# Three FFN stages merged into one program, the next stage's first rows and weights readied in the last batch

## The edit

The three stages share one set of FFN buffers and semaphores and one block, so that no engine waits for the others between them. The last batch of stage A loads and normalises the first rows of stage B, turns them between its last products, and splits stage B's first weights; its own outputs and last convolution pieces are worked off in the first batch of stage B. The last batch of stage B does the same for the first routed rows and the first part of W1 of stage C. The filter spectra lie in another order in the same buffer. In stage B, `spread_scores` now stands behind `down_product` of the same `f`.

```diff
 # stage_a, sync
-            if last:
-                sp.wait_ge(s_pc, STEPS * NP * NB)
-                next_w1.load(sp)
+            if last:
                 sp.wait_ge(s_ys[0], 32 * (NB // 2))
                 sp.dma_start(X[0][:, :, :], y_dram.rearrange("b (t p) d -> b p t d", p=P)[0]).then_inc(s_y0, 16)
+                sp.wait_ge(s_pc, STEPS * NP * b + STEPS * 3 + MULT_AT[3])
+                next_w1.load(sp)
...
 # stage_a, scalar
+                if f == 6 and last:
+                    next_hat_tile(0)
+                    next_hat_tile(1)
...
+            if last:
+                next_w1.split_hi(act, 0)
+            ffn.input_hi(act, b + 1, 0)
+            ffn.input_hi(act, b + 1, 1)
+            if last:
+                next_hat_tile(2)
+                next_hat_tile(3)
+                next_w1.split_hi(act, 1)
...
+            ffn.input_hi(act, b + 1, 2)
+            ffn.input_hi(act, b + 1, 3)
+            if last:
+                next_w1.split_hi(act, 2)
+                next_w1.split_hi(act, 3)
+                product_hi(b, par, 4, first)
...
 # stage_a, vector
-                nc.vector.tensor_tensor(out, G[n % 2][:, p // 2, p % 2, n // 2, :], zs[:, n, :], ALU.mult)\
+                nc.vector.tensor_tensor(out, G[:, p, n % 2, n // 2, :], zs[:, n, :], ALU.mult)\
                     .then_inc(s_pc, 1)
...
+                if f == 7:
+                    if last:
+                        next_w1.split_lo(dve, 0)
                     ffn.input_lo(dve, b + 1, 2)
                     ffn.input_lo(dve, b + 1, 3)
+                    if last:
+                        for k in range(1, KC):
+                            next_w1.split_lo(dve, k)
...
+                if f == 4 and last:
+                    dve.wait_ge(s_y0, 16)
+                    next_ln.dve(dve, X[0], 0)
...
+            if not last:
+                outputs(dve, b, par)
...
 # stage_b, sync
-        sp.dma_start(rk.wr, bcast(T["w_router"])).then_inc(s_vec, 16)
...
+        sp.wait_ge(ffn.s_up, ffn.tiles(0))
         m_w2.load(sp)
-        next_w1.load(sp)
...
+            if first:
+                sp.wait_ge(ffn.s_down, ffn.tiles(0) + 2)
+                next_w1.load(sp)
...
 # stage_b, scalar
-        act.wait_ge(s_cols, 48)
-        for k in range(KC):
-            m_w1.split_hi(act, k)
-        hat_tile(0, 0, 0)
-        hat_tile(0, 0, 1)
-        ffn.input_hi(act, 0, 0)
...
             ffn.input_hi(act, b + 1, 0)
             ffn.input_hi(act, b + 1, 1)
+            if last:
+                next_w1.split_hi(act, 0)
...
 # stage_b, vector
                 if first:
+                    if f == 0:
+                        rest_outputs(dve)
                     m_w2.split_lo(dve, f)
+                    if f == 2:
+                        rest_y(dve)
...
                 ffn.input_lo(dve, b + 1, t)
+                if last and t == 1:
+                    next_w1.split_lo(dve, 0)
...
 # stage_b, tensor
                 ffn.up_product(pe, b, f)
-                if f == 5 and not first:
-                    pe.wait_ge(ffn.s_xT, NT * b + NT)
-                    rk.spread_scores(pe, b - 1, ffn.side[0])
+                if first and f == 2:
+                    rest_inverse(pe)
                 if f >= 2:
                     if first:
                         pe.wait_ge(m_w2.s_lo, f - 1)
                     ffn.down_product(pe, b, f - 2)
+                if f == 5 and not first:
+                    pe.wait_ge(ffn.s_xT, ffn.rows(b) + NT)
+                    rk.spread_scores(pe, b - 1, ffn.side[0])
...
 # stage_c, sync
-        sp.wait_ge(rk.s_sct, 16 * NT * (NB - 1))
+        sp.wait_ge(ffn.s_down, ffn.tiles(0) + 2)
         m_w2.load(sp)
...
 # program
+            a, rest, a_done = stage_a(nc, lambda n: msem(f"a_{n}"), a_room, T, weights, spectra, tables, fz, s_fz, a_ffn, hat,
...
+            @block.tensor
+            def _(pe):
+                a.tensor(pe)
+                b.tensor(pe)
+                c.tensor(pe)
```

More of the change, by code:

```diff
@@ L20 @@
 import math
+from collections import namedtuple
 from contextlib import ExitStack
@@ L219, in product, with __init__, take @@
     return last
+class Room:
+    def __init__(self, nc, at, end):
+        self.nc, self.at, self.end = nc, at, end
+    def take(self, name, shape, dt=F32, line=32):
+        at = -(-self.at // line) * line
+        self.at = at + math.prod(shape[1:]) * 4
+        assert self.at <= self.end, (name, self.at, self.end)
+        return self.nc.alloc_sbuf_tensor_at(name, shape, dt, offset=at)
 def cut3(flat, at, k, n):
@@ L279, in setup @@
         w1, w2 = ffn_weights(weights)
-        G1, G2 = (spectra.raw[:, n * 2 * NP * D:(n + 1) * 2 * NP * D] for n in range(2))
+        G = filter_spectra(spectra)
         g1c, be1c, b1c = (sb(n, [P, KC if n != "b1c" else NF]) for n in ("g1c", "be1c", "b1c"))
@@ L803, in batches_loop, with filter_spectra @@
         body(2 * (n - 1) + par, n - 1, par, False, par == 1)
+def filter_spectra(spectra):
+    return spectra.raw[:, :].rearrange("p (q n h d) -> p q n h d", q=NP, n=2, h=2)
 def ffn_weights(weights):
@@ L811, in stage_a_tables @@
     return tables.halves(0, 1, 4 * P)
[L814 to L900, removed]
-                if last:
-                    sp.wait_ge(s_pc, STEPS * NP * NB)
-                    next_w1.load(sp)
-                    sp.wait_ge(s_ys[0], 32 * (NB // 2))
-                    sp.dma_start(X[0][:, :, :], y_dram.rearrange("b (t p) d -> b p t d", p=P)[0]).then_inc(s_y0, 16)
@@ new lines, in stage_a, with one, slot, sync @@
+def stage_a(nc, sem, room, T, weights, spectra, tables, fz, s_fz, ffn, hat, s_g2, X0, s_x0, X1, s_ys, zhi, zlo, y_dram,
+            ident, next_w1, s_y0, ln0, next_ln, bias_dram, s_bst, b_bias, s_bias_b):
+    inv = stage_a_tables(tables)
+    G = filter_spectra(spectra)
+    X = [X0, X1]
+    SLOTS = 4
+    pr = [room.take(f"a_pr{h}", [P, SLOTS, D], F32R, LINE) for h in "hl"]
+    zn = room.take("a_zn", [P, 2, D], F32R, LINE)
+    b2 = room.take("a_b2", [P, D])
+    zs = room.take("a_zs", [P, 4, D])
+    ta = [room.take(f"a_ta{n}", [P, D]) for n in range(2)]
+    tb = [room.take(f"a_tb{n}", [P, D]) for n in range(2)]
+    conv = room.take("a_conv", [P, 2, D])
+    STEPS = 7
+    MULT_AT = [1, 2, 3, 5]
+    s_vec = sem("vectors_loaded")
+    s_x = [[sem(f"x_loaded{p}_{h}") for h in range(2)] for p in range(2)]
+    s_zn = sem("zn_loaded")
+    s_hat = ffn.s_hat
+    s_xn = sem("x_normalised")
+    s_xb = sem("x_bias_added")
+    s_z = sem("z_spectrum_done")
+    s_zc = sem("z_spectrum_copied")
+    s_pc = sem("product_steps")
+    s_phi = sem("product_hi_done")
+    s_p = sem("product_split")
+    s_i = sem("convolution_done")
+    s_ce = sem("convolution_copied")
+    s_r = sem("ffn_output_done")
+    s_y = sem("y_done")
+    y_rows = y_dram.rearrange("b (h t p) d -> b h p t d", h=2, p=P)
+    x_rows = T["x"].rearrange("b (h t p) d -> b h p t d", h=2, p=P)
+    half = [slice(0, 2), slice(2, 4)]
+    def one(rows, b, h):
+        return rows[bass.ds(b, 1), h].rearrange("o p t d -> (o p) t d")
+    def slot(par, p):
+        return (2 * par + p) % SLOTS
+    def sync(sp):
+        sp.dma_start(b2[:, :], bcast(T["b1b"])).then_inc(s_vec, 16)
+        def load_zn(at):
+            for ph, n in enumerate(ZPH):
+                for k, src in enumerate((zhi, zhi, zlo)):
+                    sp.dma_start(zn[k * n:(k + 1) * n, ph, :].bitcast(F32), src[at, :][ph:CTX:2, :])\
+                      .then_inc(s_zn, 16)
+        load_zn(slice(0, CTX))
+        sp.wait_ge(s_bst[1], 32)
+        sp.dma_start(b_bias[:, :], bias_dram[1].rearrange("(f p) -> p f", p=P), allow_slow_non_contiguous=True).then_inc(s_bias_b, 16)
+        def store_y(b, par, h):
+            sp.dma_start(one(y_rows, b, h), X[par][:, half[h], :]).then_inc(s_ys[par], 16)
+        def load_x(b, i, par, first, h):
+            if not first:
+                sp.wait_ge(s_ys[1 - par], 32 * (i + par) - 16 + 16 * h)
+            sp.dma_start(X[1 - par][:, half[h], :], one(x_rows, b + 1, h)).then_inc(s_x[1 - par][h], 16)
+        def body(b, i, par, first, last):
+            if not last:
+                sp.wait_ge(s_z, 4 * b + 4)
+                load_zn(bass.ds((b + 1) * CTX, CTX))
+                load_x(b, i, par, first, 0)
+            if not first:
+                sp.wait_ge(s_y, NT * b)
+                store_y(b - 1, 1 - par, 1)
+            if not last:
+                load_x(b, i, par, first, 1)
+            if last:
+                sp.wait_ge(s_ys[0], 32 * (NB // 2))
+                sp.dma_start(X[0][:, :, :], y_dram.rearrange("b (t p) d -> b p t d", p=P)[0]).then_inc(s_y0, 16)
+                sp.wait_ge(s_pc, STEPS * NP * b + STEPS * 3 + MULT_AT[3])
+                next_w1.load(sp)
+            else:
@@ L906, in body @@
                 sp.wait_ge(s_y, NT * b + 2)
                 store_y(b, par, 0)
[L909 to L917, removed]
```

(333 more changed lines are left out.)

993 lines of the change are left out of this document (360 added, 633 removed).

## What the kernel has to compute

```python
# cross-attention block with a long convolution, per batch of x (16, 512, 512)
xr = _ffn(x, g1, be1, W1a, b1a, W1b, b1b)          # LayerNorm, 512->1024 SiLU, 1024->512, + x
y = xr * dcwhz                                     # times a spectral convolution of the context
y = _ffn(y, g2, be2, W2a, b2a, W2b, b2b)           # the same form
x = x + y
# mixture of depths: the top half of the rows by score goes through an FFN
scores = jnp.einsum('bsd,d->bs', hidden_states, w_router)
top_scores, top_idx = jax.lax.top_k(scores, k)
h = jax.nn.gelu(jnp.einsum('bkd,df->bkf', selected, W1) + b1)      # 512->2048
processed = jnp.einsum('bkf,fd->bkd', h, W2) + b2                  # 2048->512
output = scatter_add(hidden_states, top_idx, sigmoid(top_scores) * processed)
x = x + output
```

## The kernel as it stood

| | |
|---|---|
| time, median of 3 (lowest to highest) | 2506.38 us (2506.35 to 2507.56) |
| profiled execution, time and span | 2506.4 us, 2504.6 us |
| TensorE matmul busy | 2392.0 us (96%) |
| VectorE busy | 1482.5 us (59%) |
| ScalarE busy | 952.1 us (38%) |
| GpSimd busy | 541.2 us (22%) |
| mean granted TensorE clock | 0.983 |

### Its profile

How to read it: one execution, slowest core, us unless ns; L and a number is a source line. 1 busy time by engine, 2 the same in 40 slices (tenths; PEclk the granted TensorE clock), 3 DMA queues, 4 the chain that set the end, 5 groups by cost and what they waited for, 6 DMA issues and landing times. The chain is left out here.

```text
span 2504.6 us, 30818 instructions
## 1 busy us (share of the span) xinstructions
PE 2392.0 (96%) x10706; PEld 1956.5 (78%) x10706; DVE 1482.5 (59%) x2671; ACT 952.1 (38%) x1540; POOL 541.2 (22%) x588
## 2 busy tenths in 40 slices
PE   6889999999999997999999999999899999999997
PEld 4468888888888885787887887888678888888886
DVE  7568999989999897466666666665441221222121
ACT  4444444444444442333333333333442222222222
POOL 3211211212112120133433433433110000000000
PEclk9989999999999998999999999999899999999999
DMA  5721121111111113222222222222220110110111
GB/s 181 244 69 42 55 69 41 41 41 52 63 49 41 41 46 131 100 101 84 84 101 84 84 101 84 84 101 84 105 61 8 34 33 0 33 33 16 17 17 17
DMA packets 87745, 167.55 MB, mean 67 GB/s; under 512 B 13796, under 2 KB 14284, under 8 KB 87302
## 3 DMA queue, kind: packets, MB, share of 16 engines
q1 hardware_dynamic: 77958, 141.55, 16.4%
q0 software_dynamic: 9728, 25.24, 4.4%
HBM read 97.18 MB, written 66.28 MB: 65 GB/s over the span
## 5 line engine op out<-in xcount | busy, mean ns | idle before, releaser
L776 DVE TENSOR_TENSOR cf_hidl<-cf_up,cf_hidh 128x512 fp32r<-128x512 f32 x128 | 88.5, 692 | 536.9 <-ACT cf_hidh L765 536.9
L741 PE MATMUL bf_acc<-weights,bf_hidh 128*128 128x512 f32 x1024 | 340.5, 394 | 1.2 <-DVE weights L195 1.2
L741 PE MATMUL af_acc<-weights,af_hidh 128*128 128x512 f32 x1024 | 338.8, 392 | 0.0
L218 PE MATMUL bf_up<-bf_xTh,spectra 128*128 128x512 f32 x1024 | 317.4, 391 | 1.5 <-issue 1.5
L218 PE MATMUL af_up<-af_xTh,weights 128*128 128x512 f32 x1024 | 317.7, 392 | 0.0
L1032 DVE TENSOR_TENSOR a_ta<-a_ta,a_tb 128x512 f32<-128x512 f32 x288 | 229.1, 795 | 2.2
L218 PEld LDWEIGHTS bf_up<-bf_xTh,spectra 128*128 128x128 f32 x1024 | 193.5, 189 | 42.0 <-issue 1.8
L218 PEld LDWEIGHTS af_up<-af_xTh,weights 128*128 128x128 f32 x1024 | 193.5, 189 | 41.8
L741 PEld LDWEIGHTS bf_acc<-weights,bf_hidh 128*128 128x128 f32 x1024 | 192.4, 188 | 40.1 <-DVE weights L195 1.4
L741 PEld LDWEIGHTS af_acc<-weights,af_hidh 128*128 128x128 f32 x1024 | 192.4, 188 | 38.9
L776 DVE TENSOR_TENSOR bf_hidl<-bf_up,bf_hidh 128x512 fp32r<-128x512 f32 x128 | 87.8, 686 | 198.2 <-ACT bf_hidh L765 198.2
(11 more groups left out here) (166 smaller groups left out, 4077.7 us busy)
## 6 DMA issues: line engine op xcount, KB each, us to landing
y_mid<-tokens SPq DMA_DIRECT2D x32, 512.0 KB, 4.6
tokens<-y_mid SPq DMA_DIRECT2D x16, 1024.0 KB, 7.8
b_x<-in_x SPq DMA_DIRECT2D x16, 1024.0 KB, 5.5
out<-rk_u SPq DMA_DIRECT2D x16, 1024.0 KB, 4.3
tokens<-in_x SPq DMA_DIRECT2D x30, 512.0 KB, 7.1
tokens<-rows_by_rank SPq DMA_DIRECT2D x16, 512.0 KB, 4.3
weights_raw<-in_W SPq DMA_DIRECT2D x4, 1024.0 KB, 13.9
weights_raw<-in_W SPq DMA_DIRECT2D x8, 512.0 KB, 9.1
```

Of the source, the lines that this page charges most:

```text
L218: last = pe.matmul(out, a, b, start=(n == 0), stop=(n == len(pairs) - 1))
L741: last = pe.matmul(self.acc[t][:, :], a, b, start=(f == 0 and n == 0), stop=(f == self.nf - 1 and n == 2), skip_group_check=True)
L776: self.nc.vector.tensor_tensor(self.hid[1][:, f % 2, :], self.up[f % 2][:, :], self.hid[0][:, f % 2, :].bitcast(F32), ALU.subtract)\
```

## Forecast, written ahead of the run

TensorE, busy for 2392.0 of 2504.6 us, was taken to bound the kernel. Boundaries (31 us) and the moved line (15 us) sum to 46 us: 2506.4 - 46 = 2460 us, between 2448 and 2475.

## Measured

Faster: a run takes 1.7% less time than it did.

The changed kernel takes 2465.47 us (2463.7 to 2466.19 in 4 runs) where the kernel before took 2506.97 us on the same chip: a ratio of 0.9832 with a 95% interval of 0.9815 to 0.9849, 41.5 us less.

A forecast was written before the change was run, and what follows sets the result against it.

The forecast's parts named there:

- 31 us at the stage boundaries: Boundaries A to B and B to C: about 39 us of idle time and slow clock, less returns of 3, 2 and 3 us.
- 15 us from the moved line: Stage B: TensorE's 14 waits for the scores, 16.6 us, mostly go once spreading stands behind a down product of 12 matmuls.
- The return of 3 us expected for the splits: At A's end, ScalarE and VectorE weight splits stand between the last transposes and B's first product: 3 us of wait.
- The 2 us set aside for an inverse transform: Between A and B, the inverse transform now waits for the old outputs, which costs 2 us.
- 24 us of idle time and clock less 5 us of return: Between A and B: 20 us idle and 4 us at half clock, less 3 us for splits and 2 us for the inverse transform.
- 3 us of return there, for a late load of W2: At C's start, W2 is still loaded late, where 1.2 us of wait stood before: 3 us come back.
- 15.5 us of idle time and clock less 3 us: Between B and C: 11.5 us idle and about 4 us of clock, less 3 us for W2's late load.
- The way to a slower kernel: Stage A: spectra order and buffer addresses slow VectorE's spectral products, 6 us in each of 16 batches, 2556 us; chance slower 0.03.
- the sum: The whole expected gain: 31 us from the boundaries plus 15 us from the smaller edit, 46 us.

## Afterwards

### Why the prediction was right, and which of its terms were mis-sized

The forecast was 2460 us (2448 to 2475), from 31 us at the stage boundaries and 15 us from the moved line; 2465.47 us came out. The cause of the outcome is that TensorE stands still less: of the 40.3 us by which the span fell, 34.1 us are its idle time, and 6.2 us its busy time (2392.0 to 2385.8 us for the same 10706 matmuls, fewer of them at the lower clock). It happened at the two boundaries and at a wait that recurred in 14 batches of stage B. The moved line alone, in the old kernel, took 20.0 us off (2508.56 to 2488.6 us). Everything but the line took 22.1 us off (2508.56 to 2486.47 us), and of that the early work is the larger share: with three blocks again, and the work still early, only 8.6 us of the whole gain were lost. One block with the work still late was not run, so the two shares hold with the early work in place.

**The boundary between A and B: the right cause, about the right size.** The step was that rows normalised and turned in the preceding batch, and weights split there, would remove most of the idle time. From A's last activation to B's first the kernel went from 43.3 to 20.6 us, 22.7 us less; 18.3 us of that stayed with the engines meeting in blocks again. The old trace shows which of the early work was on the path, in ScalarE's order of time at the start of stage B and in TensorE's first operation there:

```profile
988.49 4.26 ACT L189 ACTIVATE spectra<-spectra_raw,b_g 128x1024 fp32r<-128x1024 f32 x4 [7.94 <-PEq L816]
999.32 1.52 ACT L1381 ACTIVATE b_hat<-tokens,b_bln_shift,b_bln_rstd 128x512 f32<-128x512 f32 x2 [6.56 <-POOL b_bln_shift L106]
```

```profile
1000.18 1.97 PE L749 MATMUL bf_side<-ident,b_hat 128*128 128x128 f32 x8 [13.90 <-ACT b_hat L1381]
```

ScalarE had split its half of the weights by 992.8 us, VectorE its half by 999.2 us. ScalarE then stood for 6.56 us until GpSimd had the shift of the LayerNorm, TensorE for 13.90 us until the first rows were normalised, and the last rows were turned at 1006.9 us, right ahead of the first product (1007.0 us); the rows, not the weights, came last. The return of 3 us expected for the splits was a wait of 2.9 us. The 2 us set aside for an inverse transform that waits for the old outputs did not come as a wait: its products start at 998.5 us right behind the product before. Some of the 22.7 us was not saved but moved: the last outputs and convolution pieces of stage A now run in B's first batch. In the old kernel with the line moved alone stage B takes 721.1 us, in the changed kernel 725.9, so 4.8 us of work and waits sit there, some 3 us of them the products of that transform (998.5 to 1001.5 us). So 22.7 - 4.8 = 17.9 us are left, where 24 us of idle time and clock less 5 us of return had been expected.

**The boundary between B and C: right in direction, with the wrong reason for what is left.** The step put 3 us of return there, for a late load of W2. In the old kernel TensorE stood there for its own entry to the block and for the rows:

```profile
PE cf_side L749 <- PEq L1293: 5.7, 1, 5.7
PE cf_side L749 <- DVE cf_xTl L790: 4.3, 1, 4.3
```

B's last activation and C's first came 10.2 us closer (28.3 to 18.1 us), but TensorE still waited 4.7 us after its second product, and not for W2: ScalarE waited for the last residual rows of stage B, split the next part of W1 (1.91 us) and loaded a table (1.28 us) before it activated the first tile, and VectorE did its half of that split (2.29 us) before its part of the tile. With that tile put first on both engines, the wait fell to 0.8 us and the two activations came another 4.0 us closer. Of the 10.2 us, 6.1 are the meeting of the engines that is gone and 4.1 the early work. Stage C itself, from its first activation to its last, grew by 1.2 us; 2.1 us of the 4.7 us wait lie behind its first activation (1737.1 to 1739.2 us). So 9.0 us are left here, where 15.5 us of idle time and clock less 3 us had been expected. Together the boundaries gave 22.7 + 10.2 - 4.8 - 1.2 = 26.9 us, not 31.

**The moved line: the right cause, too small a term.** The step took 15 us from 14 listed waits of 16.6 us. Stage B fell by 19.2 us (740.3 to 721.1) with the line moved alone, and with the line put back in the changed kernel stage B has 14 such waits again, 17.9 us. So the step missed in the price of a wait: 19.2 / 14 = 1.37 us where the list has 16.6 / 14 = 1.19 us. The traces show where the rest is. In a batch that waited, from the start of the last matmul ahead of the scores to the first behind them, TensorE took 1.80 to 2.16 us; with the line moved it takes 0.59 us in every batch, so 19.3 us of stage B lie there. The list counts idle time from the end that the profile gives a matmul (0.39 us behind its start), but matmuls that follow each other start 0.23 us apart, and this overlap is lost at a wait too. The last of the 15 batches that spread scores did not wait in the old kernel either (0.58 us).

**The way to a slower kernel did not come.** It was that the filter spectra in another order slow VectorE in stage A. From its first to its last activation stage A took 820.0 us before and 820.1 us after, with VectorE busy for 634.79 us in the same 697 us of both.

**What was not in the sum.** By the trace the parts that the change touches give 26.9 + 19.2 = 46.1 us, as much as the sum said, but by luck: its two terms missed in opposite directions, by 4.1 and 4.2 us. The spans fell by 40.3 us. The other 5.8 us are at the ends: setup ran 3.1 us longer to A's first activation, and the end behind C's last activation 2.6 us longer, with 0.1 us in A. Over all profiled runs A's first activation came at 149.3 and 151.5 us with the old program's setup, and at 149.9, 151.5, 152.4 and 152.7 us with the new one's; the end took 21.1 and 21.7 us with the old program, and 21.5, 23.9, 24.0 and 24.3 us with the new one. The ranges overlap, so whether the ends are slower by the change, or vary from run to run, stays open.

**The clock went as the idle time did.** From 986 to 1016 us the granted clock was 0.60 on average in the old kernel and 0.94 in the changed one. In the changed kernel matmuls started 0.23 us apart ahead of the 4.7 us wait and 0.43 us apart behind it: the lower of the two levels, 1.2 GHz, after TensorE stood still. Behind the 0.8 us that were left of this wait with C's first tile put first they stayed 0.23 us apart. The Trainium skill, "TensorE: Matmul & The Clock Gate", part 1, gives the clock gate two states, 1.2 GHz when idle and 2.4 GHz when busy; the trace of the changed kernel agrees, by 0.43 against 0.23 us.

For the table that ScalarE loads at C's start the Trainium skill, "ScalarE: Activation LUTs", section "What ACT_TABLE_LOAD costs", gives 1283 ns and 1380 ns of draining on top of it; the trace shows the 1283 ns, but a load that starts 0.01 us behind the split before it and an activation that starts 0.02 us behind the load, so here only the load counts.

### What to carry to other kernels

When stages that keep one engine busy follow each other, list what the first product of the next stage needs and find which of it comes last; here it was the rows, through LayerNorm, GpSimd and transposes, and doing that in the last batch gave 18.3 us between A and B, where removing the meeting of the engines on top of it gave 4.4. Then look at what the other engines do ahead of the first tile of the new stage: a wait and two weight splits that the first tile did not need cost 3.9 of the 4.7 us that TensorE stood there. A short wait that recurs in each batch is worth as much as a boundary: moving one line behind an independent product gave 20 us, and more than the listed waits, 16.6 us.

### What the runs showed of the hardware that was not expected

VectorE's multiply of a 128x128 tile by a column, 285 ns at its shortest and 288 ns in the median of 64, takes up to 1198 ns in the kernel before. In the batch at 1408 us the long ones lie beside GpSimd's additions of 128x512 tiles:

```profile
1407.41 0.29 DVE L1234 TENSOR_SCALAR spectra_raw<-spectra_raw,rk_scores 128x128 f32<-128x128 f32 x1
...
1408.34 1.19 DVE L1234 TENSOR_SCALAR spectra_raw<-spectra_raw,rk_scores 128x128 f32<-128x128 f32 x1
```

```profile
1407.71 5.51 POOL L1265 TENSOR_TENSOR rk_u<-rk_x,rk_rec 128x512 f32<-128x512 f32 x4
```

These multiplies lie on the way to the scores that TensorE waited for. In the whole trace 28 of the 64 are long, 1.16 to 1.20 us, two in each of 14 batches. Every one of them overlaps one of these additions, and ends 0.08 to 0.10 us after an addition ends: the one at 1408.34 us ends at 1409.53 us, the first of the four additions, 1.74 us long, at 1409.45 us. The other 36 overlap none and take 0.28 to 0.29 us. In the last batch of stage B the additions ended at 1735.3 us, ahead of the first multiply at 1735.9 us: none was long, and TensorE did not wait for the scores. So by the trace the multiply stands until GpSimd's addition is done; a kernel with these additions elsewhere was not run.
